# A decoder layer on one core: router product with swapped operands, and a different place for six steps in the written-out order

## The chip, the cores and the metric

The kernel runs on one core of a Trainium2 chip. The metric is the device time of one execution in microseconds (us). Before the change it is 690.42 us, the median of three runs (688.55, 690.42 and 692.05).

## The reference

The input x has 16 sequences of 128 tokens with 256 channels. Three blocks follow one another, each on a layer-normed input with a residual sum around it:

- a linear attention with 32 heads of 8 channels: r, k, v and g are projections of x mixed with the token before it (`xx = shifted x - x`, `xk = x + xx * maa_k` and so on), scores are weighed by a decay matrix per head, each head's output is normed, gated by silu(g) and projected;
- a causal cross attention with 16 heads of 16 channels on a context of 64 channels, with a softmax;
- a feed-forward block: 8 experts of 176 hidden rows and a shared expert of 704, that is 2112 hidden rows for every token. The router is what matters here:

```python
logits = x @ router_w.T                      # 8 experts
top_w, top_i = jax.lax.top_k(softmax(logits), 2)
combine = one_hot(top_i) * top_w / sum(top_w)
h = silu(x @ w_gate[e]) * (x @ w_up[e])      # for all experts
y = sum_e combine[e] * (h @ w_down[e])       # and a shared expert, gated
```

## The kernel before, in words

The 16 sequences are worked off in four groups of 4 (g = 0 to 3), 512 tokens each. Every engine has its own program, written out by hand; semaphores tie them together. In a group the order is: token mixing and the four projections r, k, v, g (`project(g, 0..3)`), the linear attention in eight steps u (`scores(u)`, `weigh(u, i)`, `mixed(u)`), the norm of its heads (13 small steps on VectorE, `norm_step`), the output projection, a layer norm, the cross attention for b = 0 to 3 (`query_scores`, `maxima`, `key_scores`, `exponentials`, `attend`, `attended`), its output projection `out_projection(yT, ...)`, the third layer norm, the router, and the input of the next group.

**Ticks.** The feed-forward block of group g runs while group g + 1 is worked on. It is cut into 34 ticks n (17 blocks of 128 hidden rows for each half of the tokens). The gate and up products of a tick on TensorE (`gate_up(n)`, 12 matmuls) go to silu on ScalarE (L761), to a product with up on VectorE (L1401), to a scaling by the router's weight on GpSimd (L599), to a rounded copy on ScalarE (`high_part`, L751) and to the remainder on GpSimd (`low_part`, L589). Then `down(n)` (6 matmuls) can run; TensorE issues it two ticks after its `gate_up(n)`. Two buffers `hb` and two banks are used in turn, so `gate_up(n)` waits for the VectorE product of tick n - 2. Each engine takes ticks at named points: n0, n1, n2, n3, n4, n5, then a, b and c of each x0 to x3, then y0, r0, r1. n0 holds one tick, n1 two, n2 three, y0 one, r0 three (five in the last group), r1 one. The feed-forward block of the last group runs alone at the end, in order of TensorE's 34 gate_up and 34 down.

**At the end of a group (g to g + 1).** TensorE: `attend(3)`, the eight transposes of the next group's normed input (`turn_norm(0, g + 1, tokx, 2)`, L949), the tick of y0, the output projection (L1156, which waits for the VectorE's last `yT`), the ticks of r0, the eight transposes of the third norm (`turn_norm(2, ...)`), `project(g + 1, 0)`, the router product, `project(g + 1, 1)`, the transpose of the router's result, `project(g + 1, 2)` and `(g + 1, 3)`, the transposes of the weights `cw`. VectorE: y0, `input_differences(g + 1)` (L1337 to L1341), two residual sums (L1546), the statistics, one tick, `mixed_input` c = 0 (L1349), `layer_apply` (L1318), the other ticks, r1, c = 1 to 3, the remainder of the router's input (L1563), c = 4 to 7, the router's small steps (L1580 to L1605), with `take_v` (L1359) between step 14 and step 15. `take_v` adds the bias to v and frees the bank that the second half of `project(g + 1, 3)` writes: TensorE waits for `v_ready` there. ScalarE: `mixed_input` (L711), y0, the ticks, the router's input (L894), r (L718), the router's copy (L898), k (L721), the small exp (L902), g (L726), the weights' rows (L909).

**The router.** Logits are a product with float32 data: the weights `wR` (10 columns: 8 experts, the shared gate, one of zeros) are stationary and 128 tokens stream past them, high part and low part of x one after the other. The result has experts on partitions, so ScalarE copies it to `lgT` and TensorE transposes it; VectorE then reads 40 values per token.

## Time and profile before

| | |
|---|---|
| time, median of 3 runs | 690.42 us |
| the profiled execution's own time | 690.42 us |
| its span, first to last instruction | 688.7 us |
| mean granted TensorE clock | 0.973 of full |
| TensorE matmul busy | 631.9 us (92%) |
| weight loads busy | 507.3 us (74%) |
| VectorE busy | 384.4 us (56%) |
| ScalarE busy | 269.7 us (39%) |
| GpSimd busy | 339.0 us (49%) |

PE is TensorE's matmul row, PEld its weight loads, DVE is VectorE, ACT ScalarE, POOL GpSimd, SP SyncE. A float32 matmul stands in the records as two passes, a float32r one as one. The clock column (PEclk) is the mean share of the full clock that was granted in a stretch: 1.00 is 2.4 GHz, 0.50 is 1.2 GHz. A line number (L984) is the line of the kernel before.

### The profile page before, as it was taken

To read this page: it belongs to the slowest core of one execution; us is meant where nothing else is said; L and a number is where in the kernel's file an instruction comes from. 1 tells how busy PE (TensorE), PEld (TensorE's weight loads), DVE (VectorE), ACT (ScalarE), POOL (GpSimd) and SP (SyncE) were. 2 spreads that over 40 slices of the span, in tenths; PEclk is the share of its full clock that TensorE was granted. 3 is DMA by queue.
4 is the path that set the end of the run, shared out by engine and by line. 5 is a ranking of instruction groups with operands and counts; after the bars stand their busy time and mean duration, and the time that the engine had idled before them with its cause. 6 is when DMAs were issued, how large, how long until landed. Compare 5 with 4: busy or idle time off the path is not lost.

```text
span 688.7 us, 16278 instructions
## 1 busy us (share of the span) xinstructions
PE 631.9 (92%) x6728; PEld 507.3 (74%) x6728; DVE 384.4 (56%) x780; ACT 269.7 (39%) x608; POOL 339.0 (49%) x474
## 2 busy tenths in 40 slices
PE   7887876799999999799999999799999999889997
PEld 6444455446979899545888889655879789779996
DVE  5997778688524554678533554779634244442120
ACT  4956123233234545242335545142334445143332
POOL 7673154223555656314455565313455555407666
PEclk9999989899999999999999999999999999979999
DMA  8911000020121111020120121011111111004220
GB/s 197 358 35 31 1 2 1 1 63 10 40 77 37 40 55 29 15 61 10 41 77 25 43 57 35 17 25 40 38 41 36 40 47 40 13 23 129 63 73 16
DMA packets 41540, 34.15 MB, mean 50 GB/s; under 512 B 9613, under 2 KB 40918, under 8 KB 41466
## 3 DMA queue, kind: packets, MB, share of 16 engines
q1 hardware_dynamic: 39562, 31.27, 16.3%
q10 hardware_dynamic: 1904, 1.84, 0.8%
q8 instruction: 53, 0.87, 0.5%
q14 instruction: 21, 0.17, 0.1%
HBM read 30.92 MB, written 2.17 MB: 48 GB/s over the span
## 4 chain that ended last, share of the span: by engine, by line
PE 53%; DVE 19%; POOL 14%; issue 7%; ACT 5%; DMA 1%; ACTq 0%; POOLq 0%; DVEq 0%
PE bank L984 6%; DVE A L1426 6%; PE bank L988 5%; PE bank L989 4%; PE bank L990 4%; PE bank L1156 4%; PE bank L1228 3%; POOL A L679 3%; POOL hT_last L687 3%; PE bank L1023 3%; DVE nm L1495 3%; POOL hb L599 3%; PE bank L1090 2%; PE bank L1025 2%; PE bank L1024 2%
## 5 line engine op out<-in xcount | busy, mean ns | idle before, releaser
L1401 DVE TENSOR_TENSOR hb<-hb,bank 128x256 f32<-128x256 f32 x102 | 42.5, 417 | 145.6 <-ACT hb L761 145.6
L589 POOL TENSOR_TENSOR hT<-hb,hT 128x256 fp32r<-128x256 f32 x102 | 78.2, 766 | 72.9 <-ACT hT L751 72.9
L599 POOL TENSOR_TENSOR hb<-hb,cwb 128x256 f32<-128x256 f32 x102 | 75.1, 736 | 78.1 <-DVE hb L1401 78.1
L751 ACT ACTIVATE hT<-hb 128x256 fp32r<-128x256 f32 x102 | 42.4, 416 | 131.3 <-POOL hb L599 131.3
L988 PE MATMUL bank<-xTf,wGh 128*128 128x256 f32 x272 | 83.5, 307 | 0.0
L1426 DVE TENSOR_TENSOR A<-bank,decay 128x512 f32<-128x512 f32 x128 | 77.4, 681 | 8.2 <-PE bank L1079 8.2
L989 PE MATMUL bank<-xTf,wGh 128*128 128x256 f32 x272 | 77.1, 284 | 0.0
L990 PE MATMUL bank<-xTf,wGl 128*128 128x256 f32 x272 | 77.0, 283 | 0.0
L989 PE MATMUL bank<-xTf,wUh 128*128 128x256 f32 x272 | 77.0, 283 | 0.0
L988 PE MATMUL bank<-xTf,wUh 128*128 128x256 f32 x272 | 76.9, 283 | 0.0
L990 PE MATMUL bank<-xTf,wUl 128*128 128x256 f32 x272 | 76.7, 282 | 0.0
L552 POOL TENSOR_TENSOR A<-A,mcol 128x512 f32<-128x512 f32 x32 | 34.2, 1075 | 80.4 <-PE bank L1079 62.3
L1023 PE MATMUL bank<-wDh,hT 128*128 128x256 f32 x204 | 60.1, 295 | 14.1 <-POOL hT L589 12.2
L761 ACT ACTIVATE hb<-bank 128x256 f32<-128x256 f32 x102 | 38.1, 374 | 60.6 <-PE bank L990 60.4
L1025 PE MATMUL bank<-wDh,hT 128*128 128x256 f32 x204 | 57.9, 284 | 0.0
L1024 PE MATMUL bank<-wDl,hT 128*128 128x256 f32 x204 | 57.8, 283 | 0.0
L988 PEld LDWEIGHTS bank<-xTf,wGh 128*128 128x128 f32 x272 | 51.9, 191 | 8.0 <-issue 5.6
L989 PEld LDWEIGHTS bank<-xTf,wGh 128*128 128x128 f32 x272 | 52.0, 191 | 0.2
L1023 PEld LDWEIGHTS bank<-wDh,hT 128*128 128x128 f32 x204 | 38.8, 190 | 17.7 <-POOL hT L589 15.1
L990 PEld LDWEIGHTS bank<-xTf,wGl 128*128 128x128 f32 x272 | 51.6, 190 | 0.0
L988 PEld LDWEIGHTS bank<-xTf,wUh 128*128 128x128 f32 x272 | 51.6, 190 | 0.0
L990 PEld LDWEIGHTS bank<-xTf,wUl 128*128 128x128 f32 x272 | 51.5, 189 | 0.0
(215 smaller groups left out, 1428.9 us busy)
## 6 DMA issues: line engine op xcount, KB each, us to landing
cwb<-cw_rows SPq DMA_DIRECT2D x54, 128.0 KB, 2.9
A<-cw_rows SPq DMA_DIRECT2D x18, 128.0 KB, 3.2
A<-in_x SPq DMA_DIRECT2D x4, 512.0 KB, 4.8
res<-in_x SPq DMA_DIRECT2D x4, 512.0 KB, 4.4
out_x<-res SPq DMA_DIRECT2D x8, 256.0 KB, 2.4
rawG<-in_L_ffn_w_gate SPq DMA_DIRECT2D x2, 704.0 KB, 7.0
rawU<-in_L_ffn_w_up SPq DMA_DIRECT2D x2, 704.0 KB, 7.2
cwb<-cw_rows SPq DMA_DIRECT2D x12, 112.0 KB, 2.8
```

The source lines that it names most:

```text
L589: pool.tensor_tensor(hT[:, c % 2, 1, :], hb[:, c % 2, :], hT[:, c % 2, 0, :].bitcast(F32), ALU.subtract).then_inc(h_lo, 1)
L599: pool.tensor_tensor(hb[:, c % 2, :], hb[:, c % 2, :], cwb[:, c % CWS, :], ALU.mult).then_inc(h_scaled, 1)
L751: act.activation(hT[:, c % 2, 0, :], hb[:, c % 2, :], ACT.Copy).then_inc(h_hi, 1)
L984: last = mm(bank[:, :], wA[:, i, k, m * P:(m + 1) * P], xm[:, c % 4, :], start=k == 0, stop=k == 1)
L988: mm(out_ap, wh, xh, start=start, stop=False, skip_group_check=skip)
L989: mm(out_ap, wh, xl, start=False, stop=False, skip_group_check=skip)
L990: return mm(out_ap, wl, xh, start=False, stop=stop, skip_group_check=skip)
L1023: mm(o, hi[:, t], wDh[:, j, :], start=(j == 0 and b == 0), stop=False, skip_group_check=True)
L1024: mm(o, hi[:, t], wDl[:, j, :], start=False, stop=False, skip_group_check=True)
L1025: last = mm(o, lo[:, t], wDh[:, j, :], start=False, stop=j == FB - 1, skip_group_check=True)
L1401: tt(hb[:, c % 2, :], hb[:, c % 2, :], PS[5 + c % 2][:, HT:GT], ALU.mult).then_inc(gu_used, 1)
L1426: tt(att[:, (u % 2) * 4 + i, :].rearrange("p (j t) -> p j t", j=4), PS[SCORE_BANKS[(4 * u + i) % 7]][:, :].rearrange("p (j t) -> p j t", j=4),
```

## The change

1. The router product. Its weights are split once, at the start, into a rounded part `wRh` (ScalarE, in place of `wR`) and a remainder `wRl` (one more VectorE instruction, after the 16 of L1390, announced on `router_lo`; TensorE's first `scores(0)` now waits for it). In each group, 128 tokens of x are stationary and the 10 columns of `wRh` or `wRl` stream past: three products (high-high, high-low, low-high) for each of 4 sequences and 2 halves of the channels, 24 float32r matmuls. The result has tokens on partitions, so ScalarE's copy `lgT` and TensorE's transpose are gone. TensorE issues it after `project(g + 1, 1)` rather than between `project(g + 1, 0)` and `(g + 1, 1)`.
2. `take_v` stands behind the router's last step on VectorE.
3. At the end of a group TensorE issues y0's tick and the output projection before `turn_norm(0, g + 1)`; ScalarE's `mixed_input` and GpSimd's `zero_edge` stand behind their y0; VectorE's `input_differences` stand behind the third norm's statistics. `zero_edge` waits for the last `attend` of the group instead of its last key scores.
4. On VectorE all ticks of r0 stand ahead of `layer_apply`, behind `input_differences`; `mixed_input` c = 0 joins the other three behind r1.
5. The tick of n0: on VectorE behind the 13 norm steps rather than ahead of them, on ScalarE behind the last `take_y` and the copy `cT`, on GpSimd behind the memsets of `xvp`. TensorE's `gate_up(0)` stays ahead of `mixed(7)`.

```diff
         # GpSimd
             def zero_edge(g):
                 if g:
-                    pool.wait_ge(t_ready, g * 16)
+                    pool.wait_ge(o_part, g * 4)
...
-                point(g, "n0")
                 pool.wait_ge(y_part, g * 8 + 8)
...
                     pool.wait_ge(pads, 6)
+                point(g, "n0")
                 point(g, "n1")
...
+                point(g, "y0")
                 if g + 1 < NG:
                     zero_edge(g + 1)
-                point(g, "y0")
                 layer_rstd(2, g)
         # ScalarE
-                point(g, "n0")
                 take_y(g, 3)
...
                 act.activation(cT, PS[0][:, 0:HT], ACT.Copy).then_inc(cT_ready, 1)
+                point(g, "n0")
...
+                point(g, "y0")
                 if g + 1 < NG:
                     mixed_input(g + 1)
-                point(g, "y0")
...
-                    take_rk(g + 1, 0)
-                act.wait_ge(route_made, g + 1)
-                act.activation(lgT, PS[0][:, 0:P], ACT.Copy).then_inc(route_copied, 1)
-                if g + 1 < NG:
-                    take_rk(g + 1, 1)
+                    take_rk(g + 1)
         # TensorE
                         if g == 0:
                             pe.wait_ge(w_taken, taken_by_act(8))
+                            pe.wait_ge(router_lo, 1)
...
-                if g + 1 < NG:
-                    turn_norm(0, g + 1, tokx, 2)
                 point(g, "y0")
                 pe.wait_ge(yT_ready, g * 4 + 4)
                 out_projection(yT, [(yT_ready, g * 4 + 4), (yT_ready, g * 4 + 4)], wX[:, 1], (0, 1), wout_ready)
+                if g + 1 < NG:
+                    turn_norm(0, g + 1, tokx, 2)
                 point(g, "r0")
...
                     project(g + 1, 0)
-                pe.wait_ge(xTf_hi, g * 2 + 2)
-                pe.wait_ge(xTf_lo, g * 2 + 2)
-                for k in range(KC):
-                    for z in range(2):
-                        for b in range(GB):
-                            last = mm(PS[0][32 * b:32 * b + E + 2, 0:P], wR[:, k, :], xTf[:, z, k, b * T:(b + 1) * T].bitcast(F32),
-                                      start=k == 0 and z == 0, stop=k == 1 and z == 1, skip_group_check=True)
-                last.then_inc(route_made, 1)
-                if g + 1 < NG:
                     project(g + 1, 1)
-                pe.wait_ge(route_copied, g + 1)
-                nc.tensor.transpose(PS[0][:, P:2 * P], lgT, ident[:]).then_inc(route_ready, 1)
+                for b in range(GB):
+                    t = slice(b * T, (b + 1) * T)
+                    o = PS[0][:, b * (E + 2):(b + 1) * (E + 2)]
+                    for k in range(KC):
+                        if b == 0:
+                            pe.wait_ge(xTf_hi, g * 2 + k + 1)
+                            pe.wait_ge(xTf_lo, g * 2 + k + 1)
+                        mm(o, xTf[:, 0, k, t], wRh[:, k, :], start=(k == 0 and b == 0), stop=False, skip_group_check=True)
+                        mm(o, xTf[:, 0, k, t], wRl[:, k, :], start=False, stop=False, skip_group_check=True)
+                        last = mm(o, xTf[:, 1, k, t], wRh[:, k, :], start=False, stop=k == 1, skip_group_check=True)
+                last.then_inc(route_ready, 1)
         # VectorE
+            dve.wait_ge(w_taken, taken_by_act(W_RT))
+            tt(wRl[:], PS[W_BANK[W_RT]][:, 0:KC * (E + 2)].rearrange("p (k e) -> p k e", k=KC), wRh[:].bitcast(F32),
+               ALU.subtract).then_inc(router_lo, 1)
...
-                point(g, "n0")
                 for n in range(GN_STEPS):
                     norm_step(n)
+                point(g, "n0")
...
                 point(g, "y0")
-                if g + 1 < NG:
-                    input_differences(g + 1)
...
                 layer_stats(2, g, X)
-                if g:
-                    ffn_tick(g - 1, ticks_at(g, "r0")[0])
                 if g + 1 < NG:
-                    mixed_input(g + 1, 0)
+                    input_differences(g + 1)
+                point(g, "r0")
                 layer_apply(2, g, X, tok2)
-                if g:
-                    for n in ticks_at(g, "r0")[1:]:
-                        ffn_tick(g - 1, n)
                 point(g, "r1")
                 if g + 1 < NG:
-                    for c in range(1, 4):
+                    for c in range(4):
                         mixed_input(g + 1, c)
...
-                if g + 1 < NG:
-                    take_v(g + 1)
                 dve.wait_ge(r_exp, g + 1)
...
                 nc.vector.tensor_copy(cw[:, :, E:E + 1], r_w[:, :, 1:2]).then_inc(cw_ready, 1)
+                if g + 1 < NG:
+                    take_v(g + 1)
```

## Rows read from the trace of the kernel before

**Rows 1.** The page's chain that ended last, shares of the span by engine

```profile
PE 53%; DVE 19%; POOL 14%; issue 7%; ACT 5%; DMA 1%; ACTq 0%; POOLq 0%; DVEq 0%
```

**Rows 2.** The chain in order of time (start us, us, what), groups 1 to 2

```profile
289.83 0.99 PE bank L1270 x32
290.83 3.63 PE bank L984 x8
...
302.42 1.18 PE bank L1079 x8
303.60 0.95 DVE A L1426 x2
```

**Rows 3.** Timeline of TensorE's weight loads (start us, us, engine line op, names [idle before])

```profile
269.65 0.86 PEld L949 LDWEIGHTS bank<-ident,A 128*128 128x128 f32 x8 [0.20 <-issue]
```

**Rows 4.** Timeline of VectorE, the router's steps in the last group

```profile
607.73 0.20 DVE L1580 COPY S<-bank 128x40 f32<-128x40 f32 x1 [2.94 <-PE bank L1276]
...
612.45 0.17 DVE L1605 COPY S<-S 128x4 f32<-128x4 f32 x1
```

**Rows 5.** Timeline of all engines, groups 0 to 1, around `take_v`

```profile
141.00 1.29 DVE L1359 TENSOR_TENSOR A<-bank,bvB 128x512 f32<-128x512 f32 x2
...
141.74 0.30 PEld L984 LDWEIGHTS bank<-A,wA 128*128 128x128 f32 x2 [0.76 <-DVE A L1359]
...
143.77 0.69 ACT L726 ACTIVATE A<-bank,cols 128x512 f32<-128x512 f32 x1 [0.56 <-PE bank L984]
```

**Rows 6.** Timelines of VectorE, GpSimd and TensorE, end of group 1

```profile
272.97 0.68 DVE L1337 COPY A<-bank 128x512 f32<-128x512 f32 x1
...
274.93 0.67 DVE L1546 TENSOR_TENSOR res<-bank,res 128x512 f32<-128x512 f32 x1
...
278.55 0.38 DVE L1312 BATCH_NORM_AGGREGATE mv<-st 128x2 f32<-128x6 f32 x4
...
280.77 0.72 POOL L599 TENSOR_TENSOR hb<-hb,cwb 128x256 f32<-128x256 f32 x1
...
282.92 0.38 PE L1023 MATMUL bank<-wDh,hT 128*128 128x256 f32 x1 [3.72 <-POOL hT L589]
```

**Rows 7.** Timelines of VectorE and GpSimd, group 1, points n0 and n1

```profile
166.27 0.42 DVE L1401 TENSOR_TENSOR hb<-hb,bank 128x256 f32<-128x256 f32 x1 [1.01 <-ACT hb L761]
...
172.06 1.41 DVE L1465 COPY A<-bank 128x256 f32<-128x256 f32 x4
173.39 0.41 DVE L1401 TENSOR_TENSOR hb<-hb,bank 128x256 f32<-128x256 f32 x1
175.36 0.42 DVE L1401 TENSOR_TENSOR hb<-hb,bank 128x256 f32<-128x256 f32 x1 [1.56 <-ACT hb L761]
175.70 1.40 DVE L1473 SCALAR_TENSOR_TENSOR A<-A,cols,bank 128x512 f32<-128x512 f32 x2
...
175.13 0.74 POOL L589 TENSOR_TENSOR hT<-hb,hT 128x256 fp32r<-128x256 f32 x1 [0.53 <-ACT hT L751]
```

**Rows 8.** Timeline of VectorE, the first scores of group 0

```profile
33.73 4.87 DVE L1426 TENSOR_TENSOR A<-bank,decay 128x512 f32<-128x512 f32 x8
...
42.24 9.67 DVE L1426 TENSOR_TENSOR A<-bank,decay 128x512 f32<-128x512 f32 x16 [0.32 <-PE bank L1079]
```

**Rows 9.** Timelines of ScalarE, VectorE and TensorE, end of the last group

```profile
594.38 0.37 ACT L761 ACTIVATE hb<-bank 128x256 f32<-128x256 f32 x1
...
595.48 0.41 DVE L1401 TENSOR_TENSOR hb<-hb,bank 128x256 f32<-128x256 f32 x1
...
604.93 1.90 PE L1270 MATMUL bank<-xTf,wR 128*10 128x128 f32 x32 [2.10 <-DVE xTf L1563]
```

**Rows 10.** Busy time by stretch, with the granted clock (column PEclk, after the five engines)

```profile
122.00:130.00 8.00, 4.73 (x12) 2.94 (x13) 6.08 (x16) 1.09 (x2) 1.69 (x2) 0.57 0.00 0
282.80:288.00 5.20, 5.08 (x19) 3.88 (x20) 3.84 (x7) 1.08 (x2) 0.07 (x1) 0.67 0.15 50
600.00:611.00 11.00, 8.51 (x64) 7.43 (x65) 4.60 (x17) 2.82 (x5) 0.00 (x0) 0.53 0.07 25
```

More of the change, by code:

```diff
@@ L711, in mixed_input, with take_rk @@
                 act.activation(xnT[:, 0, :, 1:T + 1], PS[2][:, :].rearrange("p (b t) -> p b t", b=GB), ACT.Copy).then_inc(xnT_act, 1)
-            def take_rk(g, key):
-                if g == 0 and not key:
+            def take_rk(g):
+                if g == 0:
                     act.wait_ge(row_in, 16 * 8)
-                for m in range(2) if not key else ():
+                for m in range(2):
                     act.wait_ge(proj_done, g * 8 + m + 1)
                     act.activation(rT[:, m, :], PS[4 if m == 0 else 2][:, :], ACT.Identity, bias=cols[:, BR, m:m + 1]).then_inc(r_ready, 1)
-                for m in range(2) if key else ():
+                for m in range(2):
                     act.wait_ge(proj_done, g * 8 + 2 + m + 1)
```

14 lines of the change are left out of this document (6 added, 8 removed).

## The prediction, made before the changed kernel was run

> **What bounds the kernel now.** Read the page's chain first: TensorE holds 53% of it, VectorE 19% and GpSimd 14% [rows 1]. No engine is the bound throughout; the place decides. Then read the chain in order of time. From the third norm of a group to the first scores of the next it is TensorE alone: router product 0.99 us, second projection 3.63 us, and so on without a hole up to the scores at 302.42 [rows 2]. Whatever is added there counts in full. Before that, at the end of a group, the chain hops between engines: TensorE sits idle 3.72 us until GpSimd has made the remainder of tick 33 [rows 6]. At n1 VectorE waits 1.56 us for a silu [rows 7], so there the round of a tick through four engines is the bound. In the closing feed-forward block TensorE is dense, so its start sets its end.
>
> **Router product and its place, three boundaries.** The times are those of groups 1 to 2. Gone are 0.99 us of TensorE and a transpose of 0.1 us. Added are 24 matmuls, each with a weight load of 128 columns and only 10 columns streamed, so the load is the price. Eight loads of 128x128 stand in 0.86 us, 0.107 us each [rows 3]. I take 24 x 0.11 = 2.7 us with the last one's flight. Bounds: 24 passes at 0.031 us (0.99 us over 32, loads of 10 columns [rows 2]) are 0.75 us; loads that overlap nothing would take 24 x 0.19 = 4.6 us, from a float32 load's own record of about 0.2 us where two stand in 0.30 us [rows 5]. The value is nearest to rows 3, whose loads have the same 128 columns.
>
> On the skill: the Trainium skill, page "TensorE: Matmul & The Clock Gate", section "Back-to-back issue gap", puts a sustained pair of load and matmul of 128 columns at about 81 ns. The eight loads here stand 107 ns apart [rows 3], so the trace does not show it; by the page 24 pairs would be 1.9 us, an estimate, and each boundary 0.8 us cheaper.
>
> Now the sum along the wait that ends last. `project(g + 1, 1)` starts at 289.83, no longer behind the old router, and ends 3.63 us later at 293.47 [rows 2]. The router then ends at 296.2. VectorE copies it at 296.3 and its small steps, exp included, take 607.73 to 612.62 = 4.89 us [rows 4]: `cw` at 301.2. Only then comes `take_v`. TensorE's load for the second half of `project(g + 1, 3)` comes 0.74 us after the start of `take_v`, and g's last silu 2.03 us after that [rows 5]: 301.2 + 0.74 + 2.03 = 304.0. The silu is 0.69 us, and the scores follow at 304.7 instead of 302.42: **+2.3 us**. TensorE's own queue would bring it there only about 0.4 us earlier (0.99 + 0.1 gone, 2.7 added, +1.6), so `take_v` is the late one and the longer router a close second. Behind the waiting matmul stand `project`'s second half, the `cw` transposes and the scores; ScalarE's g and VectorE's first `weigh` wait for them. The removed ScalarE copy (0.28 us) stood in waiting time and gives nothing. Exp was hidden beside `take_v`; bare, it costs about 0.3 us, already inside the 4.89. Three boundaries: 6.9 us; 2 x 3 to 3 x 3 us is what the bounds of the hand-off allow.
>
> **Order at the end of a group.** The output projection waits for `yT` and, before, for y0's tick; it starts 0.2 us earlier now, since eight transposes (0.86 us) left that gap. The statistics then end at about 278.7 instead of 278.93 [rows 6]. But `input_differences`, which stood in the wait for the projection, now follow: from 272.97 to 274.93 they hold VectorE 1.96 us [rows 6]. The product of tick 33 moves to 280.65, GpSimd scales it at about 281.05 instead of 280.77 [rows 6], and the rest of the round (remainder, `down(33)`, third transposes) shifts by the same 0.25 us. The old cover was the wait for two output-projection halves; the new one is GpSimd's rstd, which ended just before 280.77. `layer_apply` is ready before the last `down` either way. `mixed_input` c = 0 goes from beside rstd to behind r1, 0.7 us of VectorE; TensorE is then in eight transposes at half clock, and the first projection waits for c = 0 at most 0.1 us. Cost 0.25 us at boundaries 1-2 and 2-3, 0.2 at 0-1, where `layer_apply` itself waits: **0.7 us**. If that cover fails, c = 0 costs 0.7 us more each; if the earlier projection counts in full, -0.2 each. `zero_edge` and ScalarE's copy wait for nothing late, and ScalarE's y0 tick no longer stands behind them (0 us; SP's queue is past neither).
>
> **Tick of n0, groups 1 to 3.** Before, VectorE did tick 0's product at 166.27 in time it would have waited [rows 7]. Now it starts at 172.06 with the end of the norm steps, pushing the four copies by 0.34 us, and the whole round is late. A round from product to product takes 173.39 to 175.36 = 1.97 us [rows 7]. So product 1 comes at 172.06 + 1.97 = 174.03, product 2 at 176.00, and the norm's application L1473, 0.34 us behind it, at 176.34 instead of 175.70: +0.64 us. Check of TensorE: tick 0's remainder ends 2.48 us after its product (173.39 to 175.87 [rows 7]), at 174.54; `down(0)` of 6 matmuls (0.7 us) and 16 small ones (0.7 us) end at 176.0, just ahead. SP's fourth broadcast of weights also waits for tick 0's scaling, and has 6 us before it is used. Nothing later on that path has room, since the round stays the bound up to the output projection. Three groups: **1.9 us** (bounds: 0 if the next rounds absorb it, 1.6 x 3 = 4.8 if TensorE's delay of its small products, 173.7 to 175.3, is carried in full).
>
> **Start.** VectorE's 20-column subtraction (0.2 us, like the 40-column copy in rows 4) now stands ahead of TensorE's `scores(0)`. The scores used to be ready when VectorE came; now the first `weigh`, at 33.73 before, starts 0.2 + 1.2 us later (score to weigh takes 302.42 to 303.60 [rows 2]). But VectorE came to its fourth step at 42.24 waiting for TensorE [rows 8], with holes of about 1 us before it, so most is swallowed: **0.2 us**, bounds 0 and 1.4. ScalarE's `wRh` instead of `wR` is the same instruction.
>
> **Last group.** No `input_differences` and no next projections. Product 32 stood behind `layer_apply` (595.48) though its silu began at 594.38 [rows 9]; now it follows at 594.8, and the chain through ticks 32 and 33 to the third transposes gains about 0.65 us. Then the router: TensorE has the lower clock (0.53 over 600 to 611 [rows 10]), so a load takes twice 0.107. Three products can go when the first remainder is there; 21 x 0.21 = 4.5 us follow the second. Before, router, copy and transpose took from 604.93 to 607.73 [rows 4, 9]. So `gate_up` starts about 1.3 us later, partly at a clock that rises sooner because TensorE was dense for longer. Net **0** (bounds -0.7 and +0.9). Its weights' chain moves with it: the transposes of `cw` stand behind four gate_up anyway.
>
> **Sum.** 6.9 + 0.7 + 1.9 + 0.2 + 0 = 9.7 us. The profiled execution's own time is 690.42 us (span 688.7 and 1.7 around it), which is also the median of the runs: 690.4 + 9.7 = **700.1 us**, 1.4% slower.
>
> **Rivals.** (a) *The clock stays up, and the change is not slower.* Transposes now stand behind the output projection and shorten TensorE's idle time ahead of the third norm (3.72 us [rows 6]) by some tenths. If the clock then does not fall to 1.2 GHz, time comes back: 5.2 x 0.33 = 1.7 us at each of two boundaries, half of the 4.73 busy us = 2.4 at the first, and 8.51 x 0.47 = 4.0 at the last [rows 10]. That is 9.8 us: 690.3 us. It decides only if all four stretches stay at 2.4 GHz; against it: the idle time shrinks from 3.8 to about 3.5 us, and in the last group not at all. The Trainium skill says on the same page, in the section on the clock gate, that the low clock is the default and activity lifts it; the trace agrees. Chance 0.05. (b) *A cheap router.* With passes at 0.031 us the boundary is 1.4 us cheaper (VectorE's c = 7 then holds the copy), the last group about 3: 700.1 - 7.2 = 692.9; for it speaks only the load of 10 columns. With an n0 tick that is absorbed too, less. Chance 0.07. (c) *A dear router.* Loads that don't overlap (4.6 us) add 1.9 us to each boundary and 2.5 to the last: 708.3. For it: no row has such a load with a matmul this short. Chance 0.10. (d) *It doesn't do what it says*: the float32r products run as two passes like float32, 5.3 us: 711. Against it, the ticks' float32r matmuls stand as one pass each. Chance 0.03. The forecast has 0.75, from 696 to 704.
>
> **The numbers.** Some 0.5% (3.5 us) is what a measurement can tell from no change. (a) and half of (b) lie within it; faster has only the tail of (a). Faster 0.03, same 0.08, slower 0.89. The range 694.5 to 705 leaves out (a), most of (d) and (c), and part of (b).
>
> **What would show it.** Right: the router as 24 loads in 2.5 to 2.8 us behind the second projection; a wait of TensorE for L1359's first half ahead of the last projection; scores 2.2 to 2.7 us later after the third transposes; L1473 0.6 us later after the norm; the last group's `down(33)` 0.6 us earlier. Wrong: a granted clock of 1.00 in the stretch of rows 10, loads under 0.1 us, or a round at n1 that takes in tick 0 for nothing.

## The result, and the profile after

The changed kernel takes 700.93 us, the median of four runs (699.16 to 701.43). The kernel before takes 689.48 us in the same comparison. The ratio is 1.0155, with a 95% interval of 1.012 to 1.0192: 1.6% slower. The prediction was 700.1 us, in a range of 694.5 to 705. The profiled execution took 700.83 us with a span of 699.1 us and a mean granted TensorE clock of 0.975 (before: 690.42, 688.7 and 0.973).

Total busy time hardly moved: TensorE's matmuls went from 631.9 to 633.0 us, VectorE from 384.4 to 383.0 us. So nearly all of the 10.4 us of span is idle time of TensorE (56.8 us before, 66.1 after). The page's chain says the same: TensorE's share fell from 53% [rows 1] to 46%, and VectorE's rose from 19% to 24%.

```profile
PE 46%; DVE 24%; POOL 13%; issue 8%; ACT 7%; DMA 1%; ACTq 0%; POOLq 0%; DVEq 0%
```

To see where the time went, take the start of the same instruction in both traces at a few fixed places and subtract. A step of the difference between two places is what the stretch between them costs.

| place | before, us | after, us | later by |
|---|---|---|---|
| first `weigh`, group 0 | 33.73 | 36.14 | 2.40 |
| output projection of the linear attention, group 0 | 66.40 | 67.53 | 1.13 |
| last `yT`, group 0 | 116.07 | 119.22 | 3.15 |
| first `weigh`, group 1 | 145.99 | 150.47 | 4.48 |
| output projection of the linear attention, group 1 | 182.17 | 187.21 | 5.04 |
| last `yT`, group 1 | 271.91 | 276.90 | 5.00 |
| first `weigh`, group 2 | 303.58 | 310.83 | 7.26 |
| output projection of the linear attention, group 2 | 339.73 | 347.61 | 7.88 |
| last `yT`, group 2 | 429.48 | 437.38 | 7.90 |
| first `weigh`, group 3 | 461.00 | 471.28 | 10.28 |
| output projection of the linear attention, group 3 | 494.14 | 505.67 | 11.53 |
| last `yT`, group 3 | 585.01 | 594.93 | 9.91 |
| end of the span | 688.67 | 699.10 | 10.44 |

The steps are where the prediction put them: at the boundaries (1.33, 2.26 and 2.38 us) and at n0 (0.56, 0.62 and 1.25 us). Cross attention of groups 1 and 2 adds nothing (-0.04 and +0.02). Other steps carry a share that is not the change's. In the first row, 1.04 of the 2.40 us are there before anything that was changed: the first decay instruction, ahead of `wRl`, starts at 27.63 before and at 28.67 after, and over the fourteen traces of this document anywhere from 27.5 to 28.8, with and without the change. The rest of such shares is the clock's, which falls at different places in each execution. The first boundary is small because the kernel before had TensorE at 1.2 GHz for 6.8 us there and the one after for 3.4 us; half of the difference, up to 1.7 us, went to the changed kernel. Group 0's cross attention shows +2.0 us, though it has 6.8 us at 1.2 GHz in both: the low stretches lie at 88.6 to 95.5 us before, and at 98.0 to 101.4 and 111.7 to 115.1 us after. This stretch takes 49.6 to 52.4 us in the fourteen traces, at either end of that in kernels with and without the change. Group 3's shows -1.6 us: before has a low stretch at 546.0 to 549.4, after has none.

One share lies in the last row. In the closing feed-forward block TensorE is dense, at the full clock in both traces, and yet it issues more matmuls in the same time after than before. The columns are the stretch and its length; busy time of TensorE, its loads, VectorE, ScalarE and GpSimd, with the number of instructions; granted clock; DMA share; GB/s. First before, then after:

```profile
625.00:665.00 40.00, 40.00 (x340) 40.00 (x339) 8.60 (x20) 13.07 (x38) 28.57 (x41) 1.00 0.29 80
625.00:665.00 40.00, 40.00 (x349) 39.92 (x348) 9.28 (x23) 14.25 (x40) 24.99 (x36) 1.00 0.37 86
```

In that stretch the gate and up products stand 0.120 us apart before and 0.115 after, those of down 0.117 in both. From the sixth tick to the end this gives the changed kernel 1.6 us back (70.49 us instead of 72.05), which nothing in the prediction has. The experiment on the start, below, shows what it goes with.

The boundary 1 to 2, TensorE and VectorE, in the timeline of the changed kernel. It answers to [rows 2, 4, 5]; the columns are start, duration, engine, line, operation, names, and in brackets the idle time before:

```profile
290.70 8.03 PE L978 MATMUL bank<-A,wA 128*128 128x512 f32 x16
298.18 0.57 PE L1268 MATMUL bank<-wRh,xTf 128*128 128x10 f32 x1
298.61 0.25 PE L1269 MATMUL bank<-wRl,xTf 128*128 128x10 f32 x1
298.72 0.25 PE L1270 MATMUL bank<-wRh,xTf 128*128 128x10 f32 x1
...
301.06 0.25 PE L1270 MATMUL bank<-wRh,xTf 128*128 128x10 f32 x1
301.17 3.70 PE L975 MATMUL bank<-wA,A 128*128 128x256 f32 x16
304.71 1.88 PE L978 MATMUL bank<-A,wA 128*128 128x512 f32 x4
306.92 1.98 PE L978 MATMUL bank<-A,wA 128*128 128x512 f32 x4 [0.33 <-DVE A L1354]
...
301.35 0.20 DVE L1572 COPY S<-bank 128x40 f32<-128x40 f32 x1 [1.16 <-PE bank L1270]
...
306.09 0.17 DVE L1595 COPY S<-S 128x4 f32<-128x4 f32 x1
306.17 1.29 DVE L1354 TENSOR_TENSOR A<-bank,bvB 128x512 f32<-128x512 f32 x2
310.83 1.29 DVE L1424 TENSOR_TENSOR A<-bank,decay 128x512 f32<-128x512 f32 x2 [3.38 <-PE bank L1074]
```

Read it from below. The last halt ahead of the scores is TensorE's 0.33 us for `take_v` (L1354). That one starts behind the router's last step at 306.09. The router's copy (L1572) waits for the last short product. So the wait for `take_v` ends last, and with 0.33 us it is short: the longer router had pushed TensorE nearly as far already.

### The profile page after: what moved, and what is told of

Its sections match the earlier page's. It is cut to its first block, busy times and chain, and to the rows that moved or that the text cites. A ratio compares the mean times of both kernels' runs of the same rounds, so it can differ in the third digit from the quotient of the medians.

```text
span 699.1 us, 16211 instructions
## 1 busy us (share of the span) xinstructions
PE 633.0 (91%) x6692; PEld 510.5 (73%) x6692; DVE 383.0 (55%) x781; ACT 269.0 (38%) x604; POOL 337.2 (48%) x474
## 3 DMA queue, kind: packets, MB, share of 16 engines
q10 hardware_dynamic: 1904, 1.84, 0.8%
## 4 chain that ended last, share of the span: by engine, by line
PE 46%; DVE 24%; POOL 13%; issue 8%; ACT 7%; DMA 1%; ACTq 0%; POOLq 0%; DVEq 0%
DVE A L1424 6%; PE bank L978 5%; PE bank L982 4%; PE bank L1151 4%; PE bank L983 4%; PE bank L984 4%; POOL hb L598 3%; POOL hT_last L686 3%; POOL A L678 3%; DVE nm L1493 3%; PE bank L1223 3%; PE bank L1017 3%; PE bank L1168 2%; DVE S L1507 2%; PE bank L1085 2%
## 5 line engine op out<-in xcount | busy, mean ns | idle before, releaser
L1017 PE MATMUL bank<-wDh,hT 128*128 128x256 f32 x204 | 59.1, 290 | 15.0 <-POOL hT L588 12.4
L1019 PE MATMUL bank<-wDh,hT 128*128 128x256 f32 x204 | 56.9, 279 | 0.0
L982 PEld LDWEIGHTS bank<-xTf,wUh 128*128 128x128 f32 x272 | 51.9, 191 | 0.0
L983 PEld LDWEIGHTS bank<-xTf,wUh 128*128 128x128 f32 x272 | 51.6, 190 | 0.0
```

Source lines behind the costliest of these rows:

```text
L982: mm(out_ap, wh, xh, start=start, stop=False, skip_group_check=skip)
L983: mm(out_ap, wh, xl, start=False, stop=False, skip_group_check=skip)
L1017: mm(o, hi[:, t], wDh[:, j, :], start=(j == 0 and b == 0), stop=False, skip_group_check=True)
L1019: last = mm(o, lo[:, t], wDh[:, j, :], start=False, stop=j == FB - 1, skip_group_check=True)
```

## The experiments

**One part alone, four times.** Each kernel is the kernel before with a single part of the change. First the router part (its product, its place, the remainder `wRl` and the wait for it):

```diff
+                            pe.wait_ge(router_lo, 1)
...
+                        mm(o, xTf[:, 0, k, t], wRh[:, k, :], start=(k == 0 and b == 0), stop=False, skip_group_check=True)
+                        mm(o, xTf[:, 0, k, t], wRl[:, k, :], start=False, stop=False, skip_group_check=True)
+                        last = mm(o, xTf[:, 1, k, t], wRh[:, k, :], start=False, stop=k == 1, skip_group_check=True)
```

> The kernel before with the router part of the change alone: 24 float32r matmuls behind project(g + 1, 1), wRl at the start and TensorE's wait for it; take_v, n0 and the end-of-group order stay. Theory 'two waits side by side' (the longer router and the late take_v share one piece of time at each boundary): take_v is still in exp's time, so TensorE is the bound, 2.7 us added and 1.1 removed: scores of the next group +1.6 us at each of three boundaries, +1.3 at most in the last group, +0.2 at the start: +5 to +6.5 us over before. Rival 'each part adds up by itself': the router carries nearly all of the 2.3 us per boundary: +7 to +8 us. Rival 'the wait for wRl at the start costs 1.3 us for good': another +1.1 us, seen as the first group's norm steps coming 1.3 us later.

Measured: 700.57 us (696.42 to 702.86, six runs) against 690.9, ratio 1.0152 [1.0119, 1.0185]. The router part alone costs as much as the whole change, and more than the 5 to 6.5 us expected. Its profiled execution was its fastest (span 694.7, 6.0 us longer). The surprise stands right behind the 24 short products:

```profile
296.48 0.25 PE L1274 MATMUL bank<-wRh,xTf 128*128 128x10 f32 x1
296.59 5.39 PE L978 MATMUL bank<-wA,A 128*128 128x256 f32 x16
```

The third projection (16 matmuls) takes 5.39 us here and 3.70 us in the changed kernel above. TensorE was at 1.2 GHz in it, although its records show no idle time from 284.1 on. The same happens at its next boundary (457.6 to 461.0). That is a second price of the router, and one that differs from run to run: over all its runs this kernel has a mean granted clock of 0.964, the kernel before on the same chip 0.975.

Then `take_v` behind the router's last step, alone:

```diff
-                if g + 1 < NG:
-                    take_v(g + 1)
                 dve.wait_ge(r_exp, g + 1)
...
                 nc.vector.tensor_copy(cw[:, :, E:E + 1], r_w[:, :, 1:2]).then_inc(cw_ready, 1)
+                if g + 1 < NG:
+                    take_v(g + 1)
```

> The kernel before with take_v alone moved behind the router's last step. 'Two waits side by side': the small steps begin at the same 295.8 as before, cw is done about 1 us earlier, take_v starts at about 300.7 instead of 298.9, and the second half of the last projection waits for it: scores +1.8 us at each of three boundaries, +5.5 us in all, so router and take_v alone cost more together (about 11) than both at once (7). Rival 'each adds up': +1 to +2 us in all.

Measured: 697.8 us (694.88 to 699.2, six runs), ratio 1.0107 [1.0079, 1.0135]. Boundaries 1 to 2 and 2 to 3 cost 2.86 and 2.67 us, but TensorE has 6.8 us at 1.2 GHz at each of them here, and 3.4 before. From the start of the third projection, behind these low stretches, to the first `weigh` it is 11.24 and 10.89 us, against 9.18 before: 2.1 and 1.7 us are `take_v`'s, as the 1.8 expected. TensorE, ahead of the second half of the last projection:

```profile
301.02 1.88 PE L984 MATMUL bank<-A,wA 128*128 128x512 f32 x4
304.89 1.98 PE L984 MATMUL bank<-A,wA 128*128 128x512 f32 x4 [1.99 <-DVE A L1359]
```

The two parts are not to be added. Alone, `take_v` costs 1.7 to 2.1 us and TensorE stands idle 1.99 us for it. Behind the longer router the same stretch takes 9.66 us, so `take_v` costs 0.5 us there and TensorE waits 0.33 us. The longer router uses up the wait for `take_v`. VectorE's router steps end as early either way: without the 5.00 us that the changed kernel already carried, its last step starts at 301.1, before it was at 301.43.

The tick of n0 alone, and the end-of-group order alone:

```diff
-                point(g, "n0")
                 for n in range(GN_STEPS):
                     norm_step(n)
+                point(g, "n0")
```

> The kernel before with the tick of n0 alone moved on VectorE, ScalarE and GpSimd. My theory: the round of tick 0 starts behind the norm steps, L1473 comes 0.5 to 0.7 us later in groups 1 and 2, and 0.7 to 1.3 us later by the output projection of group 3 (point n2 has a tick less there): +1.9 to +2.5 us in all. Rival 'absorbed by the rounds behind it': +0 to +0.5 us.

Measured: 692.24 us (691.74 to 694.65, twelve runs), ratio 1.0034 [1.0016, 1.0051]. From the last `weigh` to the output projection it loses 0.65, 0.86 and 1.40 us, 2.9 us in three groups; the interval, 1.1 to 3.5 us, holds that.

```diff
-                if g + 1 < NG:
-                    turn_norm(0, g + 1, tokx, 2)
                 point(g, "y0")
...
+                if g + 1 < NG:
+                    turn_norm(0, g + 1, tokx, 2)
                 point(g, "r0")
...
-                layer_apply(2, g, X, tok2)
-                if g:
-                    for n in ticks_at(g, "r0")[1:]:
-                        ffn_tick(g - 1, n)
```

> The kernel before with the order at the end of a group alone (y0 ahead of the next group's transposes and differences, all ticks of r0 ahead of layer_apply, mixed_input c = 0 behind r1). My theory: +0.25 us at each boundary up to the third transposes, -0.4 to -0.65 us in the last group: 0 to +0.7 us in all, no difference that can be measured; take_v and the router stay as before. Rival 'the clock': with the transposes behind the output projection TensorE's idle time ahead of the third norm is shorter and the 1.2 GHz stretches there are fewer: -2 us or more, with fewer low stretches in the trace.

Measured: 691.26 us (690.06 to 693.05, twelve runs), ratio 1.0018 [1.0002, 1.0033]. In its trace the boundary 1 to 2 costs 0.22 us, and the last group gives back 0.38 us between `yT` and the router's input. The other two boundaries show -0.52 and +1.68 us; there the low stretches are 3.4 us long against 6.8 before, and 6.8 against 3.4, so they say nothing of the order. Nor are the 0.22 us the order alone: the first projection starts 0.54 us later after the last `yT` than before (14.47 against 13.93), and 0.3 of it come back as the low stretch no longer covers the start of that projection.

**One part undone in the changed kernel, twice.** `take_v` back ahead of the exp:

```diff
                 assert steps[0] == R_EXP
+                if g + 1 < NG:
+                    take_v(g + 1)
...
-                if g + 1 < NG:
-                    take_v(g + 1)
```

> The changed kernel with take_v back between the router's step 14 and step 15. 'Two waits side by side': TensorE's longer router is then the only one, the second half of the last projection starts about 0.5 us earlier at each boundary: 1 to 2.5 us faster than the changed kernel (699 us), though take_v alone cost 7 us when it was moved in the kernel before. Rival 'each adds up': 5 to 7 us faster (694 us).

Measured: 699.59 us (699.29 to 703.03, four runs), ratio to before 1.0127 [1.0095, 1.0159]. The boundary 1 to 2 costs 1.89 us instead of 2.26, 2 to 3 costs 2.57 instead of 2.38. In the second, a low stretch lies right behind the router (461.2 to 464.6). Where the clock is full from the third projection to the first `weigh`, that stretch takes 9.31 us instead of 9.90 (boundary 0 to 1) and 9.07 instead of 9.66 (1 to 2). So the place of `take_v` is worth 0.6 us at a boundary once the router stands there, close to the 0.5 expected. The ratio's interval overlaps that of the changed kernel, and the total doesn't tell the two apart.

The wait for `wRl` moved from the first scores to the seventh:

```diff
-                            pe.wait_ge(router_lo, 1)
...
+                        elif n == 6 and g == 0:
+                            pe.wait_ge(router_lo, 1)
```

> The changed kernel with TensorE's wait for wRl moved from the first score to the seventh, the one that writes the bank from which wRl is made. My theory of the start as it stands after the single parts: the wait costs 1.2 to 2 us and nothing swallows it, so this is 1 to 2 us faster than the changed kernel, and VectorE's first weigh comes about 1.2 us earlier against the end of the 16 decay instructions. Rival, the prediction's: swallowed, at most 0.2 us.

Measured: 699.43 us (698.04 to 700.84, four runs), ratio 1.0113 [1.0084, 1.0142]. The first `weigh` comes 6.12 us after the first decay instruction, as in the kernel before (6.10), and no longer 7.47 us. But in the profiled execution TensorE then fell to 1.2 GHz between 36 and 43 us, and the gain was gone by the norm. Whether the wait costs anything in the total was still open.

**The clock by itself.** The third rival said that all four low stretches ahead of a third norm are worth 9.8 us. The trace of before shows TensorE idle ahead of each of them. So the next two kernels fill that idle time with bfloat16 products of 512 columns whose result nobody reads: 18 in group 0, 14 in groups 1 and 2, 10 and then 9 in the last. Once in the kernel before, and once in the changed kernel:

```diff
                     for n in ticks_at(g, name):
+                        if name == "r0":
+                            idle_product((FILL_LAST if g == NG - 1 else FILL).get(n, 0), 4)
                         ffn_tick(g - 1, n)
+                elif name == "r0":
+                    idle_product(18, 7)
...
+                if g == NG - 1:
+                    idle_product(9, 4)
```

> The kernel before, with TensorE's idle time ahead of the third norm of each group filled with bfloat16 products whose result nobody reads (18 in group 0, 14 in groups 1 and 2, 19 in three places in the last). Theory 'the clock': the stretches of 1.2 GHz at the four ends of groups go away, and with them up to 1.7 us at each of three boundaries and 3 us in the last group: 3 to 8 us faster than before. Rival: the products only stand in the way, and the low stretches come all the same: 0 to +3 us.

Measured: 682.01 us (680.56 to 685.43, four runs) against 692.32, ratio 0.9854 [0.9826, 0.9882]. Ten microseconds faster, with more work on the busiest engine, and more than the 3 to 8 us expected. Busy time by stretch, in the kernel before with the filling (columns as above), answers to [rows 10]:

```profile
36.50:43.00 6.50, 5.74 (x73) 3.41 (x72) 4.78 (x9) 1.11 (x4) 5.80 (x4) 0.51 0.02 5
122.00:130.00 8.00, 6.94 (x35) 3.92 (x34) 5.64 (x16) 0.00 (x0) 1.69 (x2) 1.00 0.00 0
282.00:288.00 6.00, 5.30 (x27) 3.15 (x26) 4.83 (x9) 1.55 (x4) 1.77 (x3) 1.00 0.13 44
600.00:611.00 11.00, 10.45 (x105) 8.78 (x103) 6.37 (x27) 5.73 (x11) 0.00 (x0) 1.00 0.08 26
```

The clock was 0.57, 0.67 and 0.53 in the last three stretches before; now it is 1.00. The first line is a low stretch at the start, which is in some executions and not in others, whatever the kernel.

> The changed kernel with the same filling. Theory 'the clock': 3 to 8 us faster than the changed kernel; if the router's 24 short products let the clock fall by themselves (as in the run of the router part alone, where the third projection took 5.39 us instead of 3.62), a low stretch is left right behind the router, and the last group gains less than in the kernel before. Rival: no change in the low stretches, 0 to +3 us.

Measured: 695.0 us (692.93 to 696.76, ten runs), ratio to before 1.0051 [1.0034, 1.0068]. Against the kernel before with the same filling it is 13 us slower by the medians; without filling it is 11.4 us, and the two are hardly apart given the scatter. At the third norms and behind them one low stretch remains in its trace, at 299.7 to 303.1, from the last of the router's short products on.

**What the router costs with the clock up.** The kernel before with the filling and the router part; the edits are the two shown.

> The kernel before with the filling and the router part of the change; take_v, n0 and the order stay. By TensorE's sum at a full clock: +1.6 us at each of three boundaries, +1.3 at the start, and about nothing in the last group (-0.2): +6 us over the kernel with the filling, 688 us. Theory 'short products let the clock fall': up to 1.7 us more at each boundary, 688 to 693 us, with a low stretch right behind the router and a wider spread.

Measured: 689.7 us (685.3 to 692.06, twelve runs), ratio to before 0.9984 [0.9964, 1.0004]. The fair comparison is the kernel under "The start by itself" below, which has the same filling, the same wait at the start and a `wRl` too: 682.03 us, on the same chip. So the rest of the router part costs 7.7 us. In the profiled executions (687.15 and 681.6 us) it is 5.6 us of span. Each boundary costs 1.2 us, and none has a low stretch. The last group costs 2.2 us, with a low stretch at 606.6 to 610.0 behind the router. The changed kernel with the filling has none there, and takes 10.50 us instead of 12.13 from the router's second input to the sixth tick. The 2 us that the medians differ by beyond that were not traced; the mean clock over all runs is 0.983 here and 0.985 there.

The TensorE part of the boundary explains the 1.2 us. In this kernel:

```profile
287.17 7.03 PE L981 MATMUL bank<-A,wA 128*128 128x512 f32 x16
293.64 0.57 PE L1280 MATMUL bank<-wRh,xTf 128*128 128x10 f32 x1
...
296.63 3.70 PE L978 MATMUL bank<-wA,A 128*128 128x256 f32 x16
```

and in the kernel before with the filling:

```profile
286.03 3.60 PE L984 MATMUL bank<-A,wA 128*128 128x512 f32 x8
289.56 1.06 PE L1278 MATMUL bank<-xTf,wR 128*10 128x128 f32 x32
290.55 3.70 PE L984 MATMUL bank<-A,wA 128*128 128x512 f32 x8
294.09 0.27 PE L1284 MATMUL bank<-ident,S 128*128 128x128 f32 x1
294.20 3.62 PE L981 MATMUL bank<-wA,A 128*128 128x256 f32 x16
```

From the first projection's start to the third's: 296.63 - 287.17 = 9.46 against 294.20 - 286.03 = 8.17, that is 1.29 us, of which 0.1 us comes back behind it. The 24 products take 2.99 us to the start of what follows. Two projections in a row take 6.47 us to the first router product, while apart they were 3.53 and 3.54.

**Do wider products hold the clock?** The changed kernel with the filling, and one product of 512 columns behind each of six of the eight triples.

```diff
                         last = mm(o, xTf[:, 1, k, t], wRh[:, k, :], start=False, stop=k == 1, skip_group_check=True)
+                        if 0 < 2 * b + k < 7:
+                            idle_product(1, 1)
```

> The changed kernel with the filling and one more 512-column bfloat16 product (0.21 us, result unread) behind each of six of the eight triples of the router's short products. Theory 'short products let the clock fall': the low stretch behind the router (300.2 to 303.6 in the run with the filling alone) goes away; +1.3 us per boundary is paid for up to 1.7 us each where it had fallen: 693 to 697 us with a steadier time and a mean clock above 0.985. Rival: the low stretch has another cause (the idle wait for take_v) and stays: 698 to 701 us.

Measured: 697.54 us (694.0 to 699.1, six runs), ratio to before 1.0107 [1.0078, 1.0135]. Its profiled execution has no low stretch behind any router (clock 1.00 in 290 to 302, and 0.90 in the changed kernel with the filling). There, at boundary 1 to 2, it gains 0.2 us on the changed kernel with the filling. But the other two boundaries, where that kernel had no low stretch, are 0.9 us longer, and the mean clock over all runs rose only from 0.982 to 0.985, with as wide a spread. By the two ratios 0.6% are lost in all, and the total lies between the two expected ranges. The clock falls behind the short products at a boundary in three traces (the router alone, the changed kernel with the filling, and with `take_v` back), and in the last group in one more. That their shortness is the reason is not shown: of the eighteen boundaries with short products in six traces, four have the low stretch, so its absence from three more proves little.

**The start by itself.** The kernel before with the filling; VectorE makes a `wRl` that nobody reads, and TensorE's first scores wait for it.

```diff
+                            pe.wait_ge(router_lo, 1)
...
+            tt(wRl[:], PS[W_BANK[W_RT]][:, 0:KC * (E + 2)].rearrange("p (k e) -> p k e", k=KC), wR[:],
+               ALU.subtract).then_inc(router_lo, 1)
```

> The kernel before with the filling, and with only the start of the router part: VectorE makes wRl (nobody reads it) behind the 16 decay instructions and TensorE's scores(0) waits for it. Theory 'nothing swallows it': first weigh 1.3 us later after the end of L1390 and the output projection of group 0 1 to 1.5 us later than with the filling alone: 683 to 684 us. Rival, the prediction's: 0.2 us.

Measured: 682.03 us (680.38 to 685.04, six runs), ratio to before 0.9884 [0.9856, 0.9912]. The total doesn't differ from 682.01 and 682.85 us without the wait, and is below the 683 to 684 expected. The trace does show the wait. VectorE with it:

```profile
28.75 6.08 DVE L1401 SCALAR_TENSOR_TENSOR decay<-ident,S,decay 128x128 f32<-128x128 f32 x16
34.75 0.17 DVE L1403 TENSOR_TENSOR wRl<-bank,wR 128x20 fp32r<-128x20 f32 x1
36.22 1.29 DVE L1440 TENSOR_TENSOR A<-bank,decay 128x512 f32<-128x512 f32 x2 [1.30 <-PE bank L1088]
```

and without it, in the next kernel:

```profile
27.98 6.07 DVE L1398 SCALAR_TENSOR_TENSOR decay<-ident,S,decay 128x128 f32<-128x128 f32 x16
34.08 4.28 DVE L1434 TENSOR_TENSOR A<-bank,decay 128x512 f32<-128x512 f32 x7
```

From the first decay instruction to the first `weigh` 7.47 us against 6.10: the wait costs 1.37 us. Both kernels are free of low stretches from there to the norm, whose first step comes 30.05 us after the first decay instruction against 28.68 us. The whole 1.37 us arrive; nothing swallows them. The other traces agree: without a low stretch, the output projection of group 0 starts 37.50 to 37.52 us after the first decay instruction in the four kernels without the wait, and 38.87 to 38.88 us in the three with it.

Why is the total no longer? This kernel has gained something elsewhere. From the router's input in the last group to the end of the span nothing was edited, and yet it takes 80.40 us, against 82.18 in the kernel before with the filling. The same 40 us of the closing block as above, first without `wRl`, then with it:

```profile
625.00:665.00 40.00, 40.00 (x340) 40.00 (x339) 8.60 (x20) 12.78 (x38) 26.88 (x39) 1.00 0.35 69
625.00:665.00 40.00, 40.00 (x348) 40.00 (x347) 8.60 (x20) 13.13 (x38) 27.53 (x39) 1.00 0.29 72
```

All fourteen traces fall in two groups here: 339 or 340 matmuls in the six kernels without a `wRl`, 344 to 349 in the eight with one. The 1.8 us go with the new tensor, and pay for the wait at the start. `wRl` is allocated ahead of `xTf`, which the gate and up products stream, so all that follows it lies elsewhere in memory; that this is the reason was not tested.

**The one part that gained.** The kernel before with the filling, and the last group's ticks ahead of `layer_apply`.

```diff
+                ahead = len(ticks_at(g, "r0")) if g == NG - 1 else 1
                 if g:
-                    ffn_tick(g - 1, ticks_at(g, "r0")[0])
+                    for n in ticks_at(g, "r0")[:ahead]:
+                        ffn_tick(g - 1, n)
```

> The kernel before with the filling, and with the one part of the change that gained time: in the last group all ticks of r0 stand ahead of layer_apply on VectorE (nothing else of the change). Expected: 0.4 to 0.7 us below the kernel with the filling alone (682.0 us, ratio 0.985), so 681 to 682 us. Rival: with the clock up, GpSimd's round no longer sets that end and it gains nothing.

Measured: 682.85 us (679.99 to 684.99, six runs) against 690.26, ratio 0.9888 [0.986, 0.9915]. From the last residual sum to the router's input the last group takes 12.12 us instead of 12.56: the 0.44 us are there, and 0.44 us can't be told in the total. The kernel before with the filling alone is as good, and both beat the kernels before and after the change: 1.1 to 1.5% faster than before.

## Why the prediction was right, and where its steps missed

The total holds: 700.1 predicted, 700.93 measured; +9.7 us predicted for the span, +10.4 seen. The mechanisms of the boundaries and of n0 are right. That the sum comes so near is partly luck, as the terms missed in both directions. Point by point:

- **Boundaries.** Predicted 2.3 us for the hand-off and 0.25 us for the order. Seen 2.26 and 2.38 us at the second and third, for both together, and 1.33 us at the first. Part of this agreement is the clock's: of the 2.26 us, 0.6 came because the low stretch lay later and covered more of the first projection (two projections and the router take 10.47 us to the third projection, and 9.46 at the full clock in the other kernel above). Compare the changed kernel with the filling to the kernel before with the filling, where boundary 2 to 3 has the full clock in both: 2.97 us. The first projection starts 1.13 us later (next point but one), two projections and the router take 1.37 us more, and `take_v` adds 0.47 us behind them. Boundary 0 to 1, also at the full clock, costs 2.12 us: 0.26, 1.38 and 0.47. So the hand-off is 1.84 us where 2.3 was predicted, and the order up to 1.1 us where 0.25 was. The sum of 2.55 lies between the two boundaries, with other parts in it. `take_v` is the late one and the router a close second, as predicted: TensorE waits 0.33 us for it. "About 0.4 us" stood in the text, but its own figures give 0.7 (2.3 for the one, 1.6 for the other). Each alone costs much of the whole. With `take_v` undone alone the total can't be told from the changed kernel's; the router undone alone in the changed kernel was not run.
- **The router's length.** 24 x 0.11 = 2.7 us was predicted; the products start 0.111 us apart and stand in 2.99 us, as the first needs 0.43 us to the second. The Trainium skill, page "TensorE: Matmul & The Clock Gate", section "Back-to-back issue gap", gives about 81 ns for a sustained pair of load and matmul at 128 columns. The trace does not agree: 107 ns for the transposes with 128 columns [rows 3], and 111 ns here, where only 10 columns stream. TensorE's queue alone was to cost 1.6 us and costs 1.3 to 1.4. What was mis-sized is less the router than what its going away frees: two projections now run without a seam, 6.47 us where they took 3.53 and 3.54.
- **End of a group.** Predicted +0.25 us with GpSimd's round as the bound. The product of tick 33 did start late (285.44, that is 280.44 without the 5.00 us carried; predicted 280.65) and GpSimd waited for VectorE, as predicted. Both come out as +0.31 us up to the router's input in the pair with the filling. What failed is the cover of `mixed_input` c = 0. TensorE was to wait for it at most 0.1 us, since eight transposes at half the clock stood in front. They take 1.70 us at 1.2 GHz and 0.87 at 2.4 GHz, so that holds only at the low clock. With the clock up TensorE waits, and the first projection is 0.8 us later still; the prediction had 0.7 us as the price "if that cover fails". Boundary 2 to 3, the kernel before with the filling, then the changed one with it:

```profile
441.09 1.04 PE L949 MATMUL bank<-ident,A 128*128 128x128 f32 x8
441.96 3.60 PE L984 MATMUL bank<-A,wA 128*128 128x512 f32 x8
...
449.29 1.04 PE L943 MATMUL bank<-ident,A 128*128 128x128 f32 x8
450.98 5.39 PE L978 MATMUL bank<-A,wA 128*128 128x512 f32 x12 [0.66 <-DVE A L1352]
```

  In the pair without it, TensorE's wait fell to 3.42 us from 3.72 [rows 6], and the first half of the router's input came 0.29 us earlier (its second half 0.49 us later):

```profile
283.67 0.66 DVE L1332 COPY A<-bank 128x512 f32<-128x512 f32 x1
...
285.44 0.41 DVE L1399 TENSOR_TENSOR hb<-hb,bank 128x256 f32<-128x256 f32 x1
...
285.94 0.83 POOL L598 TENSOR_TENSOR hb<-hb,cwb 128x256 f32<-128x256 f32 x1 [0.74 <-DVE hb L1399]
...
288.19 0.39 PE L1017 MATMUL bank<-wDh,hT 128*128 128x256 f32 x1 [3.42 <-POOL hT L588]
```

  The scaling starts at 280.94 less the carried time, 0.17 us later than before, and the remainder's product 0.27 us later. The low clock began later too (it is at 289.2 to 292.6), and the six products of `down(33)` ran at the full clock; that paid for the 0.25 us, and the first projection lost it again.
- **n0.** Predicted 0.64 us for each of three groups; seen 0.56, 0.62 and 1.25, and 0.65, 0.86 and 1.40 in the kernel with this part alone. The mechanism is as told: product 0 stands at the end of the norm steps, the rounds to products 1 and 2 take 2.00 and 1.98 us (1.97 predicted), and TensorE's 16 small products are 1.65 us later without being carried. These are group 1's lines, to be laid beside [rows 7]:

```profile
176.38 0.41 DVE L1399 TENSOR_TENSOR hb<-hb,bank 128x256 f32<-128x256 f32 x1
176.72 1.41 DVE L1463 COPY A<-bank 128x256 f32<-128x256 f32 x4
178.38 0.42 DVE L1399 TENSOR_TENSOR hb<-hb,bank 128x256 f32<-128x256 f32 x1 [0.25 <-ACT hb L760]
180.36 0.42 DVE L1399 TENSOR_TENSOR hb<-hb,bank 128x256 f32<-128x256 f32 x1 [1.57 <-ACT hb L760]
180.71 1.41 DVE L1471 SCALAR_TENSOR_TENSOR A<-A,cols,bank 128x512 f32<-128x512 f32 x2
```

  The step that missed is "three groups alike". In group 3 another 0.55 us is lost between L1471 and the output projection. Why was not tried.
- **Start.** This step failed. It said 0.2 us, the rest swallowed by VectorE's later waits for TensorE, of about 1 us [rows 8]. The wait costs 1.37 us and all of it arrives. The idle times relied on, those between the `weigh`s at 33.73 and 42.24, go with a stretch at 1.2 GHz in that one execution (37.4 to 40.9): in the kernel before with the filling and one more edit, which has neither the wait nor such a stretch, VectorE runs through its first 20 `weigh`s without a halt. The comparison of before and after hides the price. Of its 1.13 us at the first output projection, 1.04 were there at the first decay instruction; from that one on it is 38.77 us before and 38.87 after, as the low stretch cost the kernel before 1.27 us and the wait cost the changed one 1.37. The bound given, 1.4 us, is the price.
- **Last group.** Predicted 0, bounds -0.7 and +0.9; seen +0.53 us (9.91 to 10.44). The ticks gave 0.42 us instead of 0.65. The router ran at 1.2 GHz, its products 0.213 us apart, as predicted at 0.21:

```profile
613.82 0.35 PE L1268 MATMUL bank<-wRh,xTf 128*128 128x10 f32 x1 [1.50 <-DVE xTf L1555]
...
618.73 0.35 PE L1270 MATMUL bank<-wRh,xTf 128*128 128x10 f32 x1
```

  But "a clock that rises sooner" was wrong: 1.2 GHz holds for 13.6 us (610.0 to 623.7), before it was 10.2 us. From the router's second input to the sixth tick of the closing block it took 15.02 us instead of 12.51. This is far from nothing, and the +0.53 us are small only since the closing block gave some 1.8 us back (1.6 of them from the sixth tick on) by the denser matmuls shown above, which no term has. Without them the last group costs about 2.3 us, outside the bounds.
- **The rival with the clock up** had about the right price, 9.8 us. With the filling in the kernel before, the total is 10 us lower, and the four stretches give 1.9, 1.7, 1.5 and 3.4 us, 8.4 in all. It had rightly a small chance: the change did not bring it about. The Trainium skill, page "TensorE: Matmul & The Clock Gate", says in its section on the clock gate that the low clock is the default and that activity lifts it; the filled stretches agree, at 1.00 instead of 0.53 to 0.67.

The errors by size: the start cost 1.2 us more than predicted, n0 0.5 (2.4 instead of 1.9) and the last group 2.3 without the denser matmuls. Against them stand the first boundary, 1.2 us below its term by the clock, the 1.8 us of the denser matmuls, and the low stretch that hid the price of the start. The traces' 10.4 us also hold 1.0 us from ahead of the first changed instruction and 0.4 us of low stretches in the cross attention. An estimate from these figures: the mechanisms that the prediction named cost about 12 us, not 9.7. The total is nearer than its terms.

## What to carry to other kernels

Work out a hand-off as the later of its two branches, and never as the sum of what each would cost alone. Don't let an added wait be swallowed by an idle time before you know that the idle time is there in every run: look at the granted clock of that stretch first. And where the dense engine stands idle ahead of a stretch at 1.2 GHz, price the clock before any order of instructions: here useless products in four idle times gained 10 us, as much as the dearest part of the change cost. And when one tensor more is allocated, count the matmuls of a dense stretch that was not edited: here they came 2 to 3% closer together, and that hid what the edit cost.

## What the runs showed of the hardware

- A float32r matmul of 10 columns with a new load of 128 columns costs 0.111 us at 2.4 GHz and 0.213 us at 1.2 GHz. The load of 128 columns sets that, not the columns streamed: with the same load and 128 columns streamed it is 107 ns [rows 3]. The old form, with loads of 10 columns, took 0.99 us for 32 passes, but it differs in more than the load, as its four sequences write to four different groups of partitions.
- TensorE can fall to 1.2 GHz without an idle time just before: behind 24 such products, and 13 us after its last idle time, the next projection took 5.39 us instead of 3.70. It does so in some executions only. The kernel with the router alone had a mean clock of 0.964 in six runs, the one before 0.975 in 23.
- The same gate and up products of the closing block stood 0.120 us apart in all six kernels without `wRl` and 0.115 in all eight with it, at the full clock and on each of the chips. One tensor of 20 columns more is enough: 80.40 us instead of 82.18 from the last group's router input to the end. Why is open.
- Executions of one kernel differ by 2 to 7 us, and by where the low stretches fall. A single pair of traces can credit 2 us to the wrong stretch; it takes kernels that share all but one edit, and the same state of the clock in the stretch compared, to read tenths.
